# Moving the scaling of gathered rows and the output norm from VectorE to ScalarE in the third stage of a two-layer kernel

**Profile.** One profiled execution on the slowest core, in us unless ns is written; L12 is line 12 of the kernel. 1 busy time (PEld: TensorE's weight loads), 2 busy tenths in 40 slices (PEclk: granted clock), 3 DMA queues, 4 the chain that ended last, 5 costly groups with the idle time before them and its releaser, 6 DMA issues. The chain is left out here.

```text
span 1179.3 us, 27398 instructions
## 1 busy us (share of the span) xinstructions
PE 1060.3 (90%) x8135; PEld 737.4 (63%) x8143; DVE 981.7 (83%) x3363; ACT 761.6 (65%) x1537; POOL 296.0 (25%) x757
## 2 busy tenths in 40 slices
PE   6999999969999946777767999999999999999997
PEld 4787777759766634454434666666666666666664
DVE  6777777759777656888987999999999999999996
ACT  3444444413455534445434999999999999999995
POOL 2444444540000044322400221222222222212211
PEclk9999999979999977899988999999999999999999
DMA  6411111110222212342332011111111111111110
GB/s 185 140 46 46 46 48 49 51 46 11 59 82 77 83 47 87 106 127 86 98 120 69 29 36 41 50 39 43 35 49 42 42 37 34 51 42 45 34 45 11
DMA packets 79668, 71.14 MB, mean 60 GB/s; under 512 B 11897, under 2 KB 73234, under 8 KB 79522
## 3 DMA queue, kind: packets, MB, share of 16 engines
q1 hardware_dynamic: 75026, 59.92, 16.6%
q0 software_dynamic: 4496, 9.45, 2.7%
HBM read 42.47 MB, written 26.87 MB: 59 GB/s over the span
## 5 line engine op out<-in xcount | busy, mean ns | idle before, releaser
L1853 ACT ACTIVATE pr<-sm,nmx 128x512 f32<-128x512 f32 x512 | 355.7, 721 | 36.8 <-POOL nmx L1898 32.0
L1866 DVE CUSTOM_DVE_ANT_0 sm<-bank,mask 128x512 f32<-128x512 f32 x512 | 341.2, 685 | 31.9 <-PE bank L1803 20.9
L1822 PE MATMUL bank<-ident,pr 128*128 128x128 f32 x2048 | 319.5, 278 | 9.8 <-ACT pr L1853 5.1
L1822 PEld LDWEIGHTS bank<-ident,pr 128*128 128x128 f32 x2048 | 235.2, 141 | 119.8 <-issue 86.6
L1898 POOL TENSOR_SCALAR nmx<-mx 128x1 f32<-128x1 f32 x512 | 106.6, 208 | 473.2 <-DVE mx L1866 400.2
L1803 PE MATMUL bank<-kx,qx 72*128 72x512 bf16 x512 | 195.6, 383 | 3.5 <-PEq L1307 3.0
L1874 DVE COPY y_all<-bank 128x512 f32<-128x512 f32 x256 | 175.7, 686 | 1.6 <-PE bank L1822 1.6
L1835 ACT COPY y_all<-bank 128x512 f32<-128x512 f32 x256 | 146.3, 571 | 6.8 <-PE bank L1822 5.7
L1765 PE MATMUL bank<-y_all,vpad 128*32 128x256 f32 x2048 | 136.8, 385 | 0.9 <-DVE y_all L1874 0.9
L1379 POOL DMA_INDIRECT ffn<-ys_d,slots x64 | 61.3, 958 | 248.2 <-POOLq L1000 160.0
L1430 PE MATMUL bank<-ew,x2T 128*128 128x512 f32 x128 | 71.4, 698 | 31.9 <-DVEq L1637 31.9
(11 more groups left out here) (293 smaller groups left out, 1648.2 us busy)
## 6 DMA issues: line engine op xcount, KB each, us to landing
qx<-q_d SPq DMA_DIRECT2D x128, 72.0 KB
kx<-k_d SPq DMA_DIRECT2D x128, 72.0 KB
mask<-mirror_d SPq DMA_DIRECT2D x16, 448.0 KB, 5.0
q_d<-parts SPq DMA_DIRECT2D x40, 128.0 KB
xr<-xs_d SPq DMA_DIRECT2D x72, 64.0 KB, 1.8
ys_d<-yo SPq DMA_DIRECT2D x72, 64.0 KB, 1.7
xs_rows_d<-xs SPq DMA_DIRECT2D x8, 512.0 KB, 2.6
k_d<-parts SPq DMA_DIRECT2D x24, 128.0 KB
```

The lines of the kernel that those rows point to most:

```text
L1822: i = pe.transpose(bank_of(k)[:, kt * P:(kt + 1) * P], pr[:, k % 4, kt * P:(kt + 1) * P], ident[:])
L1853: nc.scalar.activation(pr[:, n % 4], sm[:, n % 4], ACT.Exp, bias=nmx[:, n % 4:n % 4 + 1]).then_inc(D["pr_ok"], 1)
L1866: nc.vector.tensor_tensor_reduce(sm[:, n % 4], banks[n % 3], mask[:, h, first:first + S], 1.0, -3e38, ALU.mult, ALU.max, mx[:, n % 4:n % 4 ...
```

**Starting point.**

- median of 3 runs: 1180.88 us
- the profiled execution's own time: 1181.02 us
- its span: 1179.3 us, granted TensorE clock 0.958
- PE / DVE / ACT / POOL busy over the span: 90% / 83% / 65% / 25%
- third stage, 547 to 572 us (about one block): PE / DVE / ACT / POOL busy: 19.06 / 22.07 / 12.27 / 8.54 us
- third stage, one block to the next (`x2n` of L1504 starts at 546.78 and at 570.71): 23.93 us
- L1597, gathered row times weight plus x, 128x128: 64 times, 346 ns each
- L1586, output norm's subtract and multiply, 128x128: 32 times, 347 ns each
- L1602, output norm added to x, 128x128: 32 times, 348 ns each
- L1504, the same form of work on ScalarE (scale and bias, 128x128): 32 times, 478 ns each

**Computes.**

```python
# layer 0, x: (8, 512, 128); y is the gated scan output, 256 wide
y = layernorm(y, ln_w, ln_b)
y = einsum('ble,de->bld', y, out_proj_w)
y = clip(y, -10.0, 10.0)
y = layernorm(y, no_w, no_b)              # the output norm
moe = sum over the two chosen experts of weight * expert_out   # gathered rows
x = x + y + (moe + shared)
# layer 1
xn = layernorm(x)
q, k, v = xn @ Wq.T + bq, xn @ Wk.T + bk, xn @ Wv.T + bv
logits = xn @ gate_w + gate_b; top two, softmax -> gate_score
x = x + attention(q, k, v) + sum_e gate_score[e] * (xn @ expert_w[e] + expert_b[e])
```

**Change tried.** ScalarE multiplies the gathered rows by their weights (`f_weigh`) and applies mean and deviation of the output norm (`o_apply`); VectorE keeps the column weights of the norm and the sums, now as one instruction over all four tiles. On ScalarE the pieces stand in other places of the order: one half of the weighing ahead of the exponential, the other between parts 0 and 1 of q and k, the norm's Ln and Exp after part 1 instead of before part 0, the norm's scaling after part 2. On VectorE, `o_apply` now stands behind `mixed(b, 0, 0)`.

```diff
-DVE_C1, DVE_C2 = 40, 46
+DVE_C1, DVE_C2 = 28, 46
-DVE_FIRST, COUNTS_AT, IDX_AT, FFN_AT = 13, 18, 33, 24
+DVE_FIRST, COUNTS_AT, IDX_AT, FFN_AT = 13, 18, 33, 14
...
 ScalarE:
+                def o_apply(b):
+                    act.wait_ge(C["onb_ok"], b + 1)
+                    for t in range(NT):
+                        nc.scalar.activation(on[:, t], oc[:, t], ACT.Identity, scale=nmo.rstd[:, t:t + 1],
+                                             bias=o_nb[:, t:t + 1]).then_inc(C["on_ok"], 1)
+
+                def f_weigh(b, k):
+                    act.wait_ge(got[b % 2], 16 * 2 * NT * (b // 2 + 1))
+                    for t in range(NT):
+                        nc.scalar.activation(ffn[:, b % 2, k, t], ffn[:, b % 2, k, t], ACT.Copy,
+                                             scale=w_two[:, b, k, t:t + 1]).then_inc(C["ffn_ok"], 1)
...
                 def start():
...
                     y_apply(1)
                     o_rsqrt(0)
+                    o_apply(0)
+                    f_weigh(0, 0)
+                    f_weigh(0, 1)
                     x_rsqrt(0)
                     x_apply(0)
...
                 def stages(b, nxt, nxt2):
...
                     if nxt is not None:
                         y_turned(nxt)
+                    if nxt is not None:
+                        f_weigh(nxt, 0)
                     act.wait_ge(C["sh_ok"], b + 1)
                     nc.scalar.activation(rt2.ex[:], rt2.sh[:], ACT.Exp).then_inc(C["ex_ok"], 1)
+                    act.wait_ge(C["kept"], b * 128 + 16)
+                    part_of_qk(b, 0)
+                    if nxt is not None:
+                        f_weigh(nxt, 1)
+                    part_of_qk(b, 1)
                     if nxt is not None:
                         o_rsqrt(nxt)
-                    act.wait_ge(C["kept"], b * 128 + 16)
-                    part_of_qk(b, 0)
-                    part_of_qk(b, 1)
                     act.wait_ge(C["v_ps"], b + 1)
                     nc.scalar.copy(v_all...)
                     act.wait_ge(C["gwT_ps"], b + 1)
                     nc.scalar.copy(gwT[0:E], banks[6][0:E, :]).then_inc(C["gwT_ok"], 1)
                     part_of_qk(b, 2)
+                    if nxt is not None:
+                        o_apply(nxt)
                     if nxt2 is not None:
                         y_apply(nxt2)
...
 VectorE:
                 def o_apply(b):
                     refined(nc, dve, own1, nmo, C["ro"], b + 1)
-                    for t in range(NT):
-                        i = own1.did(nc.vector.scalar_tensor_tensor(on[:, t], oc[:, t], nmo.mv[:, t, 0:1], no_rows[:, 0],
-                                                                    ALU.subtract, ALU.mult))
-                    own1.after(i)
+                    nc.vector.scalar_tensor_tensor(o_nb[:], nmo.mv[:, :, 0], -1.0, nmo.rstd[:], ALU.mult, ALU.mult).then_inc(C["onb_ok"], 1)
 
                 def x_stats(b):
-                    dve.wait_ge(got[b % 2], 16 * 2 * NT * (b // 2 + 1))
+                    rows = tiles_of(x1, b)
                     for k in range(2):
-                        for t in range(NT):
-                            if k:
-                                own1.after(own1.n - NT + 1)
-                            i = own1.did(nc.vector.scalar_tensor_tensor(tile_of(x1, b, t), ffn[:, b % 2, k, t], w_two[:, b, k, t:t + 1],
-                                                                        tile_of(x1, b, t), ALU.mult, ALU.add))
-                    own1.after(i)
+                        dve.wait_ge(C["ffn_ok"], 2 * NT * b + NT * (k + 1))
+                        own1.now(nc.vector.tensor_tensor(rows, ffn[:, b % 2, k], rows, ALU.add))
                     assert own1.n == FFN_AT, own1.n
-                    for t in range(NT):
-                        i = own1.did(nc.vector.scalar_tensor_tensor(tile_of(x1, b, t), on[:, t], nmo.rstd[:, t:t + 1],
-                                                                    tile_of(x1, b, t), ALU.mult, ALU.add))
-                    own1.after(i)
+                    dve.wait_ge(C["on_ok"], NT * b + NT)
+                    own1.now(nc.vector.tensor_tensor(on[:], on[:], no_rows[:, 0].unsqueeze(1).broadcast_to([P, NT, DM]), ALU.mult))
+                    own1.now(nc.vector.tensor_tensor(rows, on[:], rows, ALU.add))
                     norm_stats(nc, dve, own1, gap, nmx, lambda t: tile_of(x1, b, t), C["vx"])
...
                     dve.sem_inc(C["gw_ok"], 1)
+                    mixed(b, 0, 0)
                     if nxt is not None:
                         o_apply(nxt)
-                    mixed(b, 0, 0)
```

More of the change, by code:

```diff
@@ L1322, in two_layers_kernel @@
             y_nb = wb("y_nb", [P, TT])
+            o_nb = wb("o_nb", [P, NT])
             x_nb = wb("x_nb", [P, NT])
@@ L1326, in two_layers_kernel @@
             names = ("vy", "ry", "vo", "ro", "vx", "rx", "yn_ok", "yT_ps", "yT_ok", "out_ps", "out_ok", "x2_ok", "x2T_ps", "x2T_ok", "lg_ps", "lg_ok", "sh_ok", "ex_ok", "gw_ok", "gwT_ps", "gwT_ok", "bias_ps",
-                     "bias_ok", "ex_ps", "mix_ok", "qk_ps", "qk_ok", "minus_ok", "bv_ok", "bv_ps", "nb_ok", "kept", "v_ps", "v_ok",
+                     "bias_ok", "ex_ps", "mix_ok", "qk_ps", "qk_ok", "minus_ok", "bv_ok", "bv_ps", "nb_ok", "onb_ok", "on_ok", "ffn_ok", "kept", "v_ps", "v_ok",
                      "own_y", "own_1", "own_2", "own_ac")
```

**Predicted.** VectorE, busy 22 of 25 us, was taken to set the 23.9 us block; 0.36 to 0.56 us per block, some 3.3 us in seven, against 2.7 us lost at the start gave minus 0.6 us: 1180.2 us, range 1177.0 to 1182.6.

**After the run.** New time over old: 0.9965, so close to no change.

| | before | changed |
|---|---|---|
| median of 14 runs each | 1181.74 us (1179.95 to 1183.75) | 1178.22 us (1174.56 to 1180.27) |
| the profiled execution's own time / its span | 1181.02 / 1179.3 us | 1179.16 / 1177.4 us |
| VectorE / ScalarE busy, 425 to 640 us | 174.61 / 90.41 us | 163.68 / 122.69 us |

The ratio is 0.9965, 95% interval 0.9956 to 0.9974: 3.5 us by the medians, 4.1 by the ratio. The kernel is faster by clearly more than 0.2%.

A forecast was written before the change was run, and what follows sets the result against it.

The forecast's parts named there:

- the three terms of its sum: Third stage: bias product 0 to 0.2 us later, 0.56 us gained behind the bias sum per block, 2.7 us lost at start.
- VectorE's order sets the block: Third stage: VectorE is the fullest engine, 22 of 25 us, and its order sets the 23.9 us from block to block.
- the work ahead of the bias sum: Ahead of the bias sum: about 0.95 us less VectorE work only lengthens its wait from 0.27 to about 1.2 us.
- ScalarE's copies of v and of the gates: ScalarE behind parts 0 and 1: copies expected 0 to 0.2 us later, worth 0 to minus 0.2 us.
- four weighing pieces of 1.65 us: ScalarE's run ahead of the copies: four scaling pieces, 1.65 us, would now stand inside it with the Ln and Exp.
- the case of earlier copies: ScalarE's copies come earlier and VectorE's wait vanishes: up to 6 us gained; faster by over 0.2% had chance 0.22.
- Behind the bias sum four whole-block instructions for twelve: VectorE, bias sum to statistics: 3.51 us become four instructions of 0.70 us, 2.95 us in all, 0.56 us gained.
- everything after it shifts by as much: Behind the bias sum: all later work shifts by the 0.56 us gained, since the scaled operands are ready.
- The start would lose 2.7 us: Stage start, nothing overlaps: ScalarE's three groups of about 1.6 us delay VectorE's finish from 443.6 to about 446.4.

**Why the prediction was right in its range and wrong in its size.**

Three marks divide a block: "gates" is VectorE's last instruction for the router's weights, "bias sum" is VectorE's adding of the experts' bias product to x, and "x2n" is the start of ScalarE's normalising of the next block's x, on which the next block's matmuls wait.

The main cause of the outcome: per block, two stretches of VectorE's order became shorter, from the gates to the bias sum by 0.39 us (4.74 to 4.35; one block 1.2) and from the bias sum to the next x2n by 0.5 us (9.1 to 8.6), in the profiled run 7.0 us over seven blocks. The start of the stage paid back 1.9, and the stretches whose length goes with TensorE's granted clock another 1.9 (1.4 us less from x2n to the gates, 3.3 us more in the last block), which leaves 3.3 us in the stage. The medians of the whole program are 3.5 us apart; the two profiled executions only 1.9, as the changed one was 1.4 us longer outside the stage, where the programs are the same. The prediction said 1180.2 us (1177.0 to 1182.6), 0.6 us of gain, with 0.22 for faster by over 0.2%; measured were 1178.22 us, inside the range, and a gain of 0.35%, which was the less likely side. That the time lay inside the range is in part luck: the three terms of its sum came to 5.2 us of gain instead of 0.6, and 1.9 us of that was taken back by something the sum did not have.

Point by point:

- **VectorE's order sets the block, and the work ahead of the bias sum (the norm's four instructions, 0.95 us less) is off the path: right for the old order, in part wrong for the new one.** Taking it out lengthened VectorE's wait for the bias product from 0.27 to 0.73 us, not to the 1.2 us forecast, as the product came earlier. A kernel with the new order but the norm's work left on VectorE had no wait there, took 4.63 us in that stretch and so gained only 0.1 us per block: the removed 0.95 us mattered for 0.27 of them.
- **ScalarE's copies of v and of the gates, which the bias product waits for, would come 0 to 0.2 us later: the step that failed.** They came 0.36 us earlier, counted from the gates (2.08 against 2.44 us). Q and k are split into three parts each, and ScalarE takes parts 0 and 1 ahead of these copies; with the norm's Ln and Exp no longer ahead of it, part 0 started 2.15 us ahead of the gates instead of 0.18. I had put four weighing pieces of 1.65 us into ScalarE's run between the parts, at the price of the normalising pieces. The weighing took 1.26 us and lay wholly in a time in which part 1 had to wait for TensorE (it ended at 602.60, part 1 started at 602.69). With the pieces at 1.65 us it would have ended 0.3 us behind that, an estimate from these rows. A piece takes 392 ns where the normalising one takes 478; it has one column operand (the scale) and not two, and is a Copy where the other is an Identity, and no run changed one of these alone. The Trainium skill, "ScalarE: Activation LUTs", section "What ACT_TABLE_LOAD costs", gives about 93 ns for each such operand; the trace has a difference of 86. Over seven blocks the term was put at 0 to 1.4 us of loss and measured 3.5 us of gain, of which 0.8 came from the one block in which the gates were late and ScalarE and TensorE were ahead anyway. The prediction did name the case of earlier copies, with VectorE's wait gone and up to 6 us gained; but the wait grew, and 0.27 us of wait and 0.56 us per block come to 5.8 us only without the start's loss, 3.1 us with it.
- **Behind the bias sum four whole-block instructions for twelve, 0.56 us per block: right.** Measured 0.49 to 0.56. That everything after it shifts by as much held up to x2n only. With the weighing alone moved it was 0.77, with the norm alone moved minus 0.27: all of this gain is the weighing's, and here the norm's move costs part of it, as it needs two whole-block instructions of 0.7 us for four of 1.14 us together.
- **The start would lose 2.7 us: right in kind, mis-sized.** It lost 1.86 us, for the same reason: eight weighing pieces in 2.43 us, not 3.2. The loss was the order's alone. With the weighing put ahead of the norm's scaling, half of it into the wait for the norm's variance, the same work took 3.0 us less.
- **What the sum did not have: TensorE's clock.** It runs at 1.2 GHz around the end of a block, after a wait of about 4 us for VectorE, for 0 to 10 us, and the stretch from x2n to the gates takes 9.6 to 11.2 us accordingly. In the profiled runs the changed kernel had 10 us more of it in the stage than the kernel before, and over all runs its mean granted clock was 0.949 against 0.954. That this is the clock was shown on the changed kernel by keeping TensorE busy in that wait: with 14 matmuls nobody reads in it, the stretch went to 9.61 to 9.68 us in all blocks but the first and block 5 (counted from 0; the last section has what it waited for), the time from 1178.2 to 1173.4 us, and the 3.0 us of the better start, of which none had been seen in the time without these matmuls (1178.9 us), arrived (1169.6 us).

What stays open is why a given variant gets long or short low stretches. The kernel with the new order alone had 14 us more at low clock than the kernel before and was 2.5 us slower, though its two stretches of VectorE's order and its start were together no longer. In every kernel the same wait precedes them, and its length does not order them: with the weighing alone moved it was 4.0 us in most blocks and the low time 85 us, with the norm alone moved 4.7 and 68. What decides between 0, 3.4 and 6.8 us was not isolated. So how much of the measured 3.5 us would be there at another alignment of the same change is not known. With TensorE kept busy in both kernels the same change was worth 7.6 us, not the 4.3 expected from the stretches and the start; part of the rest is low clock that remained in the kernel before.

**What to carry to other kernels.**

Price work on ScalarE by its own form: a Copy with one column operand was 86 ns shorter than an Identity with two, and four of them ended 0.09 us before the wait they stood in was over. Work that moves to another engine should be put into that engine's waits also in the prologue, where no other block hides it. And where an engine that is not the fullest waits once per block and its clock drops there, gains of one or two microseconds elsewhere can be swallowed by it or doubled: read the granted clock in each repetition, and its mean over all executions, before a small difference is put down to the change, and try keeping that engine busy first.

**What the runs showed of the hardware that was not expected.**

**Matmuls nobody needs made the kernel faster.** 14 of them (bf16, 128x512) in each block, 3.19 us, put where TensorE waits for VectorE, took 4.8 us off the changed kernel's median and 9.3 off the one with the weighing earlier in the start, but only 0.8 off the kernel before, where the wait they fill is longer (1.46 us of it were left, against 0.90) and low stretches remained. In the last block, which has no such wait, they cost 1.8 us.

**A clearing by GpSimd holds up a tiny copy on VectorE.** In the sixth block (block 5, counted from 0) x2n to gates took 11.5 us in the kernels with TensorE kept busy, at full clock, where their other blocks took 9.6. The changed kernel's timeline:

```profile
572.16 3.54 POOL L1391 MEMSET vpad<- 128x4096 f32 x1
...
573.82 0.19 DVE L150 TENSOR_TENSOR rt_sh<-rt_lg,rt_m 128x32 f32<-128x32 f32 x1
573.93 1.81 DVE L151 COPY rt_kill<-rt_m 128x8 f32<-128x8 f32 x1
575.28 1.88 PE L1460 MATMUL bank<-x2T,wqkv 128*128 128x512 f32 x4
...
597.47 0.17 DVE L151 COPY rt_kill<-rt_m 128x8 f32<-128x8 f32 x1
```

The copy of 128x8 takes 1.81 us and ends just as GpSimd's clearing does (575.74 and 575.70); in the next block it takes 0.17. It is so in all nine kernels: there the copy took 1.12 to 2.12 us, by when it started, and ended 0.02 to 0.04 us behind the clearing. In the kernels with TensorE kept busy the copy was 1.9 us longer than elsewhere, as much as the block's stretch. No run took the clearing away. The VectorE instructions beside it, of other kinds, keep their length. The Trainium skill, "GPSIMD Engine Reference", section "1. Specifications", has VectorE contend with GpSimd for their shared SBUF interfaces in a 2-port mode or with two SBUF inputs. The copy has one input, so it could only be the first, which no run here tested; the TENSOR_TENSOR at 573.82 has two inputs, starts during the clearing and takes its usual 0.19 us, so with this clearing the trace does not bear out the second.
